# Masking an attention's probabilities on GpSimd and normalising its sums channel-major by way of DRAM

## The chip, the cores and the metric

The kernel runs on one core of one Trainium2 chip. The metric is device time in microseconds; lower is better.

## The reference

A layer norm, then causal attention with ALiBi slopes and a mixture of experts side by side, both added to the input. Shapes: x is 32 x 512 x 256; 16 heads of 16 channels; 8 experts of 1024 hidden channels, two of them per token.

```python
qkv = x @ w_attn.T                                   # x: 32, 512, 256
att = einsum('bhqd,bhkd->bhqk', q, k) / sqrt(16)
bias = where(rel <= 0, slopes * rel, -inf)           # rel = key - query
att = softmax(att + bias)
y = einsum('bhqk,bhkd->bhqd', att, v)
y = y @ w_proj.T
# out = x + attention(xn) + mixture_of_experts(xn)
```

Only the attention part is changed here.

## The kernel before

The program has three phases: attention, routing, experts. The attention phase handles one batch of 512 tokens per **turn** of a loop, 32 turns. A turn is cut into 24 **points** (POINTS): 8 pairs of heads by 3 units of each pair's score columns. At point k TensorE issues, in this order, `scores(k)` (L888, keys on partitions, queries in columns), `score_maxima` for the head pair four pairs ahead (L862, which runs over into the next batch), and `piece(k)` (L926), one of: a product for the next batch's q and k (points 1, 3, 5, 7), its values (9, 11), transposes of the finished y of the batch before (13, 15), its projection (17, 19), transposes of the normalised x of the batch after next (21, 23), the weighted sums of a group of four heads (points 8, 10, 14, 16, 20, 22, and 2, 4 of the next turn), and `turn_y` (12, 18, and 0, 6 of the next turn). The order on every engine is written out by hand; engines meet only at semaphores.

The causal mask is added on TensorE: for each 128-column diagonal tile four small bf16 matmuls with `maskT` add -2^100 (L899 in `scores`, L877 in `score_maxima`). `scores` and `score_maxima` exchange three PSUM pairs of banks, `units`, so two waits tie them to the other engines: `score_maxima` of point k waits for ScalarE's exp of point k-1, and `scores` of point k waits for VectorE's `maximum` of point k-2.

ScalarE runs the exps (`exps`, L721) and copies out of PSUM ahead of them at fixed points: `high_qk`, `keep_v`, `keep_xt`, `keep_yt`, `keep_y`, `keep_c`. VectorE runs `maximum`, `negate`, `low_qk`, the layer norm's `statistics`, `guess` and `scale_x`, `add_input`, and two reductions over a share of the experts' weights (`w_amax`).

`weighted_sums` (L903) multiplies `v_ones` (each head's 16 channels and 16 columns of ones) with the exps: `ps_y` holds for four heads 16 rows of sums and 16 equal rows of the softmax denominator, channels on partitions. `keep_y` copies it to SBUF, `turn_y` (L919) turns it back in four f32 transposes, and VectorE's `normalise` (L580) takes a reciprocal and scales, tokens on partitions. GpSimd's `split_y` (L468) splits the result into two f16 parts, 16 transposes (`transpose_y`, L841) turn them channel-major, ScalarE and VectorE (`keep_yt`) copy them to `yT`, and `project` (L852) multiplies.

GpSimd also does `place_v`, the inverse root of the layer norm (`root`) and `split_x`. All DMAs of this phase are issued by SP, in one hand-written order (L394): q and k go through DRAM to be stacked (`store_q`, `store_k`, `stack_qk`), and `rows_c` (L368) writes the maxima's rows into `q_st` in four DMAs per group.

Of the kernel before, what the change touches and what calls it, by code (L numbers as in the profile page):

```python
# [85 lines left out]
def attention_phase(nc, top, x, waT, wpT, wr, w1, w2, c_krows, c_ident, c_ident32, c_maskT, xhl_dram, acc_dram,  # L86
                    qk_dram, logits, scales):
# [6 lines left out]
    with ExitStack() as ctx:  # L94
# [21 lines left out]
        ident32 = sb("ident32", [P, P], F32)  # L116
# [20 lines left out]
        y_sums = sb("y_sums", [P, T], F32)  # L137
        y_rec = sb("y_rec", [P, NT, HPG], F32)
        y_nrm = sb("y_nrm", [P, NT, C], F32)
        y_hl = sb("y_hl", [P, 2, NT, C], F16)  # L140
# [20 lines left out]
        with nc.Block() as block:  # L161
            @block.sync
            def _(sp):
                sp.dma_start(xin[:], x_v[0]).then_inc(x_landed, 16)
                for dst, src in ((wa32[:], waT.rearrange("(c p) n -> p c n", p=P)),
                                 (wp32[:], wpT.rearrange("(c p) n -> p c n", p=P)),
                                 (wr32[:], wr.rearrange("(c p) n -> p c n", p=P)),
                                 (ident[:], c_ident), (ident32[:], c_ident32),
                                 (maskT[:].bitcast(U16), c_maskT)):
                    sp.dma_start(dst, src).then_inc(s_w, 16)  # L170
# [9 lines left out]
                sp.wait_ge(s_w, 6 * 16)  # L180

            @block.vector
            def _(dve):
                dve.memset(q_row[:], 0.0)
                dve.memset(scales[:, M_1:M_2 + 1], 0.0)
                dve.wait_ge(s_w, 6 * 16)
# [88 lines left out]
        exp_done = sem("exp_done")  # L275
        pv_ready = sem("pv_ready")
        y_kept = sem("y_kept")
        y_turned = sem("y_turned")
        y_rec_made = sem("y_rec_made")
        y_normed = sem("y_normed")  # L280
        y_split = sem("y_split")
        yt_ready = sem("yt_ready")
        yt_hi = sem("yt_hi")
        yt_lo = sem("yt_lo")
# [13 lines left out]
        Y_TURNED_AT = (13, 15)  # L298
        PROJECT_AT = (17, 19)
        X_TURNED_AT = (21, 23)  # L300
# [3 lines left out]
        def run_turns(eng, turn):  # L304

            turn(0, first=True)
            with eng.Fori(1, NB - 2) as i:
                turn(i)
            turn(NB - 2, norm=False)
            turn(NB - 1, norm=False, front=False)  # L310
# [19 lines left out]
        with nc.Block() as block:  # L330
            @block.sync
            def _(sp):
# [35 lines left out]
                def rows_c(b, g):  # L368
                    sp.wait_ge(c_kept, 4 * b + g + 1)
                    n = 2 * NT  # L370
                    for s in range(2):
                        for part in range(2):
                            lo, at = 64 * s + ROW_MAX + part, (2 * s + part) * n
                            sp.dma_start(q_st[lo:lo + 1, 2 * g:2 * g + 2, :].rearrange("o m (t q) -> o (m t) q", q=P),
                                         c_rows[at:at + n, g % 2, :]).then_inc(c_in[g], 16)
# [18 lines left out]
                def turn(i, first=False, norm=True, front=True):  # L394
                    if not first:
                        stack_qk(i, 3)
                    if norm:
                        load_x(i + 2)
                    if not first:
                        load_res(i - 1)  # L400
                    load_share(i, first)
                    if front:
                        store_q(i + 1, 0)
                    rows_c(i, 1)
                    if front:
                        store_k(i + 1, 0)
                        stack_qk(i + 1, 0)
                        store_q(i + 1, 1)
                    rows_c(i, 2)
                    if front:  # L410
                        store_k(i + 1, 1)
                        stack_qk(i + 1, 1)
                    rows_c(i, 3)
                    if front:
                        stack_qk(i + 1, 2)
                    if not first:
                        store_acc(i - 1)
                    if front:
                        rows_c(i + 1, 0)
                    if norm:  # L420
                        store_xhl(i + 2)
# [3 lines left out]
                for h in range(2):  # L425
# [3 lines left out]
                    stack_qk(0, 2 * h + 1)  # L429
                rows_c(0, 0)  # L430
                store_xhl(1)
                run_turns(sp, turn)
                load_res(NB - 1)
                store_acc(NB - 1)
# [4 lines left out]
            def _(pool):  # L439
# [27 lines left out]

                def split_y(b):  # L468
                    if not first_batch(b):
                        pool.wait_ge(yt_ready, 2 * b)  # L470
                    pool.wait_ge(y_normed, 4 * b + 4)
                    apart(pool)
                    pool.tensor_copy(y_hl[:, 0], y_nrm[:]).then_inc(y_split, 1)
                    pool.wait_ge(y_split, 2 * b + 1)
                    pool.tensor_tensor(y_hl[:, 1], y_nrm[:], y_hl[:, 0], ALU.subtract).then_inc(y_split, 1)
# [9 lines left out]
                def turn(i, first=False, norm=True, front=True):  # L485
                    place_v(i)
                    if not first:
                        split_y(i - 1)
                    if norm:
                        root(i + 2)  # L490
                        split_x(i + 2)

# [3 lines left out]
                run_turns(pool, turn)  # L496
                split_y(NB - 1)

            @block.vector
            def _(dve):  # L500
# [79 lines left out]
                def normalise(b, g):  # L580
                    if g == 0 and not first_batch(b):
                        dve.wait_ge(y_split, 2 * b)
                    dve.wait_ge(y_turned, 4 * b + g + 1)
                    rows = ps_y[:].rearrange("p (t j s d) -> p t j s d", t=NT, j=HPG, s=2)
                    dve.reciprocal(y_rec[:], rows[:, :, :, 1, 0]).then_inc(y_rec_made, 1)
                    dve.wait_ge(y_rec_made, 4 * b + g + 1)
                    dve.scalar_tensor_tensor(  # L587
                        y_nrm[:, :, g * HPG * HD:(g + 1) * HPG * HD].rearrange("p t (j d) -> p t j d", j=HPG),
                        rows[:, :, :, 0, :], sc(Y_SC),
                        y_rec[:].rearrange("p t (j o) -> p t j o", o=1).to_broadcast([P, NT, HPG, HD]),  # L590
                        ALU.mult, ALU.mult).then_inc(y_normed, 1)

                def keep_yt(b):
                    dve.wait_ge(yt_ready, 2 * b + 2)
                    dve.tensor_copy(yT[:, 1], ps_m[:].bitcast(F16).rearrange("p (c t) -> p c t", c=NC)
                                    ).then_inc(yt_lo, 1)
# [11 lines left out]
                def evacuate(i, k, first, front):  # L608

                    if front:  # L610
                        if k == 0:
                            keep_xt(i + 1)
# [5 lines left out]
                    if not first:  # L618
                        if k == 1:
                            normalise(i - 1, 2)  # L620
                        if k == 7:
                            normalise(i - 1, 3)
                        if k - 1 == Y_TURNED_AT[1]:
                            keep_yt(i - 1)
                        if k - 1 in PROJECT_AT:
                            add_input(i - 1, PROJECT_AT.index(k - 1))
                    if k in (13, 19):
                        normalise(i, (13, 19).index(k))

                def between(i, k, norm):  # L630

                    if norm:
                        if k in (5, 6, 9, 10):
                            statistics(i + 2, (5, 6, 9, 10).index(k))
                        if k == 10:
                            guess(i + 2)
                        if k in (14, 15, 16, 17):
                            scale_x(i + 2, (14, 15, 16, 17).index(k))
# [11 lines left out]
                def turn(i, first=False, norm=True, front=True):  # L650
# [21 lines left out]
                keep_logits(0)  # L672
                for pr in range(LEAD):
# [5 lines left out]
                normalise(NB - 1, 2)  # L679
                normalise(NB - 1, 3)  # L680
                keep_yt(NB - 1)
# [4 lines left out]
            def _(act):  # L686
# [4 lines left out]

                def keep_yt(b):
                    act.wait_ge(yt_ready, 2 * b + 1)
                    act.activation(yT[:, 0], ps_m[:].bitcast(F16).rearrange("p (c t) -> p c t", c=NC), ACT.Copy
                                   ).then_inc(yt_hi, 1)
# [16 lines left out]
                def keep_c(b, g):  # L712

                    if g >= 2:
                        act.wait_ge(c_in[g - 2], 64 * (b + 1))
                    elif not first_batch(b):
                        act.wait_ge(c_in[g + 2], 64 * b)
# [14 lines left out]
                def keep_y(b, g):  # L732
                    act.wait_ge(pv_ready, 4 * b + g + 1)
                    if g or not first_batch(b):
                        act.wait_ge(y_turned, 4 * b + g)
                    act.activation(y_sums[:], ps_y[:], ACT.Copy).then_inc(y_kept, 1)

                def evacuate(i, k, first, norm, front):
# [6 lines left out]
                    if not first:  # L745
                        if k == 5:
                            keep_y(i - 1, 3)
                        if k - 1 == Y_TURNED_AT[0]:
                            keep_yt(i - 1)
# [5 lines left out]
                def turn(i, first=False, norm=True, front=True):  # L755
# [14 lines left out]
                keep_yt(NB - 1)  # L770

            @block.tensor
            def _(pe):
# [22 lines left out]
                def transpose_x(b, part, has_y):  # L796
# [3 lines left out]
                    elif has_y:  # L800
                        pe.wait_ge(p_kept, 2 * (b - 3) + 2)
# [39 lines left out]
                def transpose_y(b, part, front):  # L841

                    if part:
                        pe.wait_ge(yt_hi, b + 1)
                    elif front:
                        pe.wait_ge(v_kept, 2 * (b + 2) + 2)
                    else:
                        pe.wait_ge(p_kept, 2 * b)
                    pe.wait_ge(y_split, 2 * b + part + 1)
                    transpose_rows(y_hl[:, part]).then_inc(yt_ready, 1)  # L850

                def project(b, n):  # L852
# [866 lines left out]
```

## Time and profile before

| | us |
|---|---|
| median of 3 runs | 2709.19 (2707.69 to 2711.93) |
| the profiled execution | 2709.11 |
| its span | 2707.3 |
| PE, DVE, ACT, POOL busy | 2426.1, 1854.1, 1651.7, 612.2 |
| a middle turn of the attention loop | 44.45 |
| from the last keep_y to the end of the last add_input | 13.4 |

The profile gives times in microseconds from the span's start. PE is TensorE, PEld its weight loads, DVE VectorE, ACT ScalarE, POOL GpSimd, SP the queue from which the DMAs are issued; L12 is line 12 of the kernel. In brackets stands how long an engine was idle just before, and who ended it. The attention phase ends at about 1513 us; the rest, routing and experts, is not touched by the change.

### The profile page before, as it was taken

To read this page: it belongs to the slowest core of one execution; us is meant where nothing else is said; L and a number is where in the kernel's file an instruction comes from. 1 tells how busy PE (TensorE), PEld (TensorE's weight loads), DVE (VectorE), ACT (ScalarE), POOL (GpSimd) and SP (SyncE) were. 2 spreads that over 40 slices of the span, in tenths; PEclk is the share of its full clock that TensorE was granted. 3 is DMA by queue.
4 is the path that set the end of the run, shared out by engine and by line. 5 is a ranking of instruction groups with operands and counts; after the bars stand their busy time and mean duration, and the time that the engine had idled before them with its cause. 6 is when DMAs were issued, how large, how long until landed. Compare 5 with 4: busy or idle time off the path is not lost. (4 is left out here: it accounts for less than half of the span.)

```text
span 2707.3 us, 83601 instructions
## 1 busy us (share of the span) xinstructions
PE 2426.1 (90%) x31108; PEld 1616.0 (60%) x31108; DVE 1854.1 (68%) x3399; ACT 1651.7 (61%) x2455; POOL 612.2 (23%) x935
## 2 busy tenths in 40 slices
PE   2799999999999999999999129999989998999991
PEld 1455555555655555555555117777767776777771
DVE  3788888888888888888887584455544554555442
ACT  1576666666666666766667336666656665666660
POOL 2022222121222222222221000032322322223224
PEclk9899999999999999999999659999999999999996
DMA  2334343434343434343442551243333343334434
GB/s 89 111 116 147 115 144 118 145 113 150 111 146 111 152 115 144 118 144 122 136 132 74 167 164 54 60 126 123 120 114 115 118 130 103 123 118 120 128 91 142
DMA packets 261512, 329.51 MB, mean 122 GB/s; under 512 B 36138, under 2 KB 217946, under 8 KB 261210
## 3 DMA queue, kind: packets, MB, share of 16 engines
q1 hardware_dynamic: 249060, 293.70, 33.3%
q0 software_dynamic: 12288, 33.57, 4.3%
q8 instruction: 110, 1.80, 0.3%
q14 instruction: 54, 0.44, 0.1%
HBM read 204.41 MB, written 121.63 MB: 120 GB/s over the span
## 5 line engine op out<-in xcount | busy, mean ns | idle before, releaser
L564 DVE TENSOR_REDUCE maxima<-units 128x2 f32<-128x768 f32 (+3 forms) x1024 | 815.9, 819 | 137.1 <-PE units L877 132.6
L729 ACT ACTIVATE probs<-units,scales 128x1024 f32<-128x1024 f32 (+1 forms) x768 | 742.6, 969 | 268.5 <-PE units L899 268.0
L1423 ACT ACTIVATE relu<-ps_h,b1s,scales 128x320 f32<-128x320 f32 x512 | 316.1, 617 | 310.3 <-PE ps_h L1561 306.8
L1561 PE MATMUL ps_h<-xb,w1s 128*128 128x320 f16 x3072 | 503.0, 300 | 1.1 <-DVE xb L1448 0.7
L1383 POOL DMA_INDIRECT yg<-y_scratch,rows_q x256 | 271.7, 1061 | 902.3 <-DMA y_scratch<-yo 482.4
L1574 PE MATMUL ps_o<-w2s,hs 128*128 128x256 f16 x3072 | 419.4, 273 | 7.2 <-DVE yo L1475 7.2
L1465 DVE TENSOR_TENSOR hs<-relu,hs 128x640 f16<-128x640 f32 x256 | 209.3, 824 | 306.9 <-ACT hs L1423 306.9
L1561 PEld LDWEIGHTS ps_h<-xb,w1s 128*128 128x128 f16 x3072 | 295.4, 98 | 103.5 <-ACT hs L1423 1.1
L1574 PEld LDWEIGHTS ps_o<-w2s,hs 128*128 128x128 f16 x3072 | 299.0, 98 | 73.8 <-DVE yo L1475 9.9
L913 PE MATMUL ps_y<-probs,v_ones 128*32 128x512 f32 (+3 forms) x4096 | 330.2, 440 | 1.0 <-DVE y_nrm L587 1.0
L1423 ACT ACTIVATE hs<-ps_h,b1s,scales 128x320 f16<-128x320 f32 x512 | 311.8, 609 | 0.0
L871 PE MATMUL units<-k_st,q_st 51*128 51x384 f16 (+3 forms) x2048 | 284.3, 300 | 24.7 <-ACT probs L729 18.9
L894 PE MATMUL units<-q_st,k_st 53*128 53x512 f16 (+3 forms) x2048 | 295.8, 304 | 4.8 <-DMA q_st<-c_rows 4.1
L899 PE MATMUL units<-maskT 64*128 64x64 bf16 (+1 forms) x4096 | 229.4, 202 | 0.0
L1544 PE MATMUL ps_x<-place,xg 128*128 128x320 f16 x1024 | 165.1, 305 | 64.1 <-DMA xg<-xhl_scratch 49.4
L899 PEld LDWEIGHTS units<-maskT 64*128 64x128 bf16 x4096 | 189.7, 96 | 50.2 <-issue 0.4
L877 PEld LDWEIGHTS units<-maskT 64*128 64x128 bf16 x4096 | 181.6, 95 | 51.9 <-issue 1.0
L778 PE MATMUL ps_m<-xT,wa 128*128 128x512 f16 x768 | 191.4, 386 | 20.4 <-DVE xT L540 13.8
L1487 DVE SCALAR_TENSOR_TENSOR spare<-yg,weight,spare 128x256 f32<-128x256 f32 x256 | 106.9, 479 | 146.7 <-DMA spare<-acc_scratch 113.0
L894 PEld LDWEIGHTS units<-q_st,k_st 53*128 53x128 f16 x2048 | 98.3, 93 | 182.6 <-issue 124.1
L877 PE MATMUL units<-maskT 64*128 64x64 bf16 x4096 | 202.0, 189 | 0.0
L913 PEld LDWEIGHTS ps_y<-probs,v_ones 128*32 128x32 f32 x4096 | 107.8, 109 | 113.9 <-issue 79.0
(141 smaller groups left out, 2726.5 us busy)
## 6 DMA issues: line engine op xcount, KB each, us to landing
qk_scratch<-qk_rows SPq DMA_DIRECT2D x128, 256.0 KB, 2.3
xg<-xhl_scratch SPq DMA_DIRECT2D x64, 512.0 KB, 3.9
q_st<-qk_scratch SPq DMA_DIRECT2D x256, 96.0 KB, 2.2
k_st<-qk_scratch SPq DMA_DIRECT2D x256, 96.0 KB, 2.2
xin<-x SPq DMA_DIRECT2D x32, 512.0 KB, 4.3
xhl_scratch<-xhl SPq DMA_DIRECT2D x32, 512.0 KB, 2.6
qk_scratch<-qk_rows SPq DMA_DIRECT2D x128, 128.0 KB, 2.0
w_share<-w SPq DMA_DIRECT2D x64, 256.0 KB, 5.0
```

Of the source, the lines that this page charges most:

```text
L564: last = dve.tensor_reduce(maxima[:, g % 2, :, at_q:at_q + 1].rearrange("p s o -> p (s o)"), units[:, M_SLOT[r], :, at:at + n], AX.X, ALU.max)
L729: act.activation(probs[:, g % 2, 2 * jj:2 * jj + 2, r * T:r * T + size], units[:, S_SLOT[r], :, 0:size], ACT.Exp, scale=sc(S_INV)).then_in ...
L871: pe.matmul(units[:, M_SLOT[r], s, at:at + n], q_st[rows, pr, qt * P:n], k_st[rows, pr, 0:n], start=True, stop=False, skip_group_check=True)
L877: last = pe.matmul(units[:, M_SLOT[r], s, key:key + P // 2], maskT[rows, 0, half], maskT[rows, 1, half, half * (P // 2):(half + 1) * (P // ...
L894: pe.matmul(units[:, S_SLOT[r], s, at:at + size], k_st[rows, pr, kt * P:(kt + 1) * P], q_st[rows, pr, kt * P:T], start=True, stop=False, s ...
L899: last = pe.matmul(units[:, S_SLOT[r], s, at:at + n], maskT[rows, 1, half], maskT[rows, 0, half, 0:n], start=False, stop=(half == 1), skip ...
L913: last = pe.matmul(ps_y[32 * j:32 * j + 32, kt * P:T], v_ones[:, kt, g * HPG + j, :], probs[:, g % 2, j, P_OFF[kt]:P_OFF[kt] + T - kt * P] ...
L1383: pool.indirect_dma_start(yg[:, k, j], None, y_dram[odd], bass.IndirectOffsetOnAxis(ap=rows_q[:, k, bb, j:j + 1], axis=0)).then_inc(yg_lan ...
L1423: last = act.activation(dst, ps_h[:, k % H_BANKS, 0:GS], ACT.Relu, bias=b1s[:, e, m:m + 1], scale=sc(UP_SC))
L1465: dve.tensor_tensor(hs[:, half, 1, at:at + 2], relu[:, at:at + 2], hs[:, half, 0, at:at + 2], ALU.subtract).then_inc(h_lo, 1)
L1561: last = pe.matmul(ps_h[:, k % H_BANKS, 0:GS], w1s[:, l, c, e, at:at + P], xb[:, r, c, e].rearrange("p b s -> p (b s)"), start=(n == 0), s ...
L1574: last = pe.matmul(ps_o[:, t, 0:C], hs[:, half, l, k, lo:hi], w2s[:, r, half * MH + k, e], start=(half == 0 and k == 0 and n == 0), stop=( ...
```

## The change

Three edits.

1. Masks. `scores` adds the mask on TensorE for pair 0 alone; after the exps GpSimd sets the entries above the diagonal to zero with `affine_select`, four selections per group of four heads, each over 4 x 128 columns of 128 partitions. `weighted_sums` waits for them (`masked`). `score_maxima` keeps its masks.
2. Normalisation. `turn_y`, `normalise` on VectorE, `transpose_y` and both `keep_yt` go. `keep_y`'s result is stored to DRAM (`store_y`); `load_y` brings back the denominators as 128 x 64 and the sums channel-major; VectorE takes the reciprocal (`reciprocals`, point 10), `store_rec` and `load_rec` bring it back spread over 16 channels each, and GpSimd multiplies and splits straight into `yT`.
3. Order. The transposes of x move to points 15 and 17, the projection to 19 and 21; the layer norm's statistics to 0 to 3, its scaling to 9 to 11; x is loaded three batches ahead. `rows_c` issues two DMAs per group instead of four. TensorE waits for `p_kept` at each turn's end. SP's order is new.

```diff
-        Y_TURNED_AT = (13, 15)
-        PROJECT_AT = (17, 19)
-        X_TURNED_AT = (21, 23)
+        X_TURNED_AT = (15, 17)
+        PROJECT_AT = (19, 21)
+        STATISTICS_AT = (0, 1, 2, 3)
+        SCALE_AT = (9, 10, 10, 11)
+        RECIPROCALS_AT = 10
...
                 def rows_c(b, g):
                     sp.wait_ge(c_kept, 4 * b + g + 1)
-                    n = 2 * NT
+                    n = 4 * NT
                     for s in range(2):
-                        for part in range(2):
...
+                        sp.dma_start(q_st[lo:lo + 2, 2 * g:2 * g + 2, :].rearrange("l m (t q) -> l (m t) q", q=P),
+                                     c_rows[s * n:(s + 1) * n, g % 2, :]).then_inc(c_in[g], 16)
+
+                def store_y(b, g):
+                    sp.wait_ge(y_kept, 4 * b + g + 1)
+                    sp.dma_start(y_raw[b, g], y_sums[:, g % 2]).then_inc(y_stored[g % 2], 16)
+
+                def load_y(b):
+                    for n in range(2):
+                        sp.wait_ge(y_stored[n], 32 * (b + 1))
...
+                    parts = y_raw[b].rearrange("g (j s d) t -> s d (g j) t", j=HPG, s=2)
+                    sp.dma_start(sums[:], parts[1, 0].rearrange("h (e t) -> h e t", e=P // NH)).then_inc(sums_in, 16)
+                    if not first_batch(b):
+                        sp.wait_ge(y_split, 2 * b)
+                    for c in range(NC):
+                        values = y_raw[b, 2 * c:2 * c + 2].rearrange("g (j s d) t -> s (g j) d t", j=HPG, s=2)[0]
+                        sp.dma_start(y_cols[:, c], values).then_inc(y_in, 16)
+
+                def store_rec(b):
+                    sp.wait_ge(y_rec_made, b + 1)
+                    sp.dma_start(rec_dram[b].rearrange("h (e t) -> (h e) t", e=P // NH), y_rec[:]).then_inc(rec_stored, 16)
+
+                def load_rec(b):
+                    sp.wait_ge(rec_stored, 16 * (b + 1))
...
+                    for c in range(NC):
+                        heads = rec_dram[b, HALF * c:HALF * c + HALF].rearrange("(h o) t -> h o t", o=1)
+                        sp.dma_start(y_recs[:, c], heads.to_broadcast([HALF, HD, T])).then_inc(recs_in, 16)
...
     # SP: the order of one turn
     stack_qk(i, 3)
     load_res(i - 1)
+    rows_c(i, 1)
     load_share(i, first)
     store_q(i + 1, 0)
+    store_y(i - 1, 3)
     store_k(i + 1, 0)
+    load_y(i - 1)
     stack_qk(i + 1, 0)
     store_q(i + 1, 1)
     rows_c(i, 2)
     store_k(i + 1, 1)
+    store_rec(i - 1)
+    store_y(i, 0)
+    load_rec(i - 1)
     stack_qk(i + 1, 1)
     rows_c(i, 3)
+    store_y(i, 1)
     stack_qk(i + 1, 2)
+    store_xhl(i + 2)
     rows_c(i + 1, 0)
+    load_x(i + 3)
     store_acc(i - 1)
+    store_y(i, 2)
...
+                def normalise(b):
+                    pool.wait_ge(y_in, 16 * NC * (b + 1))
+                    pool.wait_ge(recs_in, 16 * NC * (b + 1))
+                    pool.tensor_tensor(y_cols[:], y_cols[:], y_recs[:], ALU.mult).then_inc(y_normed, 1)
...
+                    pool.tensor_copy(yT[:, 0], y_cols[:]).then_inc(y_split, 1)
+                    pool.tensor_tensor(yT[:, 1], y_cols[:], yT[:, 0], ALU.subtract).then_inc(y_split, 1)
+
+                def mask(b, g, r):
+                    pool.wait_ge(exp_done, POINTS * b + (2 * g + 1) * UNITS + r + 1)
+                    for kt in SCORE_TILES[r]:
+                        own = probs[:, g % 2, :, P_OFF[kt]:P_OFF[kt] + P]
+                        pool.affine_select(out=own, in_=own, pattern=[[0, HPG], [1, P]], compare_op=ALU.is_ge, fill=0.0,
+                                           base=0, channel_multiplier=-1).then_inc(masked, 1)
...
     # GpSimd: the order of one turn
+    mask(i, 0, 0)
+    mask(i, 0, 1)
     place_v(i)
+    mask(i, 0, 2)
     root(i + 2)
+    masks(i, 1)
     split_x(i + 2)
+    normalise(i - 1)
+    split_y(i - 1)
+    masks(i, 2)
+    masks(i, 3)
...
+                def reciprocals(b):
+                    dve.wait_ge(sums_in, 16 * (b + 1))
...
+                    dve.reciprocal(y_rec[:], sums[:]).then_inc(y_inverse, 1)
+                    dve.wait_ge(y_inverse, b + 1)
+                    dve.tensor_scalar(y_rec[:], y_rec[:], sc(Y_SC), None, ALU.mult).then_inc(y_rec_made, 1)
...
                 def weighted_sums(b, g, part):
                     if part == 0:
                         pe.wait_ge(exp_done, POINTS * b + 2 * (g + 1) * UNITS)
+                        pe.wait_ge(masked, NT * (NG * b + g) + 2)
...
-                            pe.wait_ge(y_normed, 4 * b + g)
+                            pe.wait_ge(y_kept, 4 * b + g)
+                    else:
+                        pe.wait_ge(masked, NT * (NG * b + g) + NT)
```

## Rows read from the trace of the kernel before

**Rows 1.** The page, busy us, share of the span, instructions of each engine.
```profile
PE 2426.1 (90%) x31108; PEld 1616.0 (60%) x31108; DVE 1854.1 (68%) x3399; ACT 1651.7 (61%) x2455; POOL 612.2 (23%) x935
```

**Rows 2.** Busy time by stretch: a middle turn; the last turn.
```profile
842.75:887.20 44.45, 43.56 (x656) 25.98 (x653) 38.76 (x76) 30.66 (x40) 10.56 (x21) 1.00 0.39 131
...
1460.85:1494.00 33.15, 28.58 (x443) 16.42 (x447) 18.55 (x34) 23.42 (x31) 4.21 (x3) 1.00 0.19 62
```

**Rows 3.** TensorE's timeline in one turn: start us, us, line, out<-in.
```profile
845.29 0.34 PE L894 MATMUL units<-q_st,k_st 53*128 53x384 f16 x2
...
849.08 0.25 PE L899 MATMUL units<-maskT 64*128 64x64 bf16 x4
...
849.16 0.33 PE L871 MATMUL units<-k_st,q_st 51*128 51x384 f16 x2
...
849.60 0.66 PE L923 MATMUL ps_y<-ident,y_sums 128*128 128x128 f32 x4
...
850.19 0.34 PE L894 MATMUL units<-q_st,k_st 53*128 53x384 f16 x2
...
850.70 0.28 PE L871 MATMUL units<-k_st,q_st 51*128 51x256 f16 x2
...
852.38 0.23 PE L885 MATMUL units<-ident,c_hl 128*32 128x128 f16 x1
...
860.58 0.39 PE L894 MATMUL units<-q_st,k_st 53*128 53x512 f16 x2
...
874.04 0.23 PE L885 MATMUL units<-ident,c_hl 128*32 128x128 f16 x1
...
880.03 0.39 PE L871 MATMUL units<-k_st,q_st 51*128 51x512 f16 x2 [0.47 <-ACT probs L729]
...
883.43 1.46 PE L778 MATMUL ps_m<-xT,wa 128*128 128x512 f16 x6 [0.39 <-DVE xT L540]
```

**Rows 4.** Groups by line, 800 to 1220 us: busy, mean ns, idle before.
```profile
L729 ACT ACTIVATE probs<-units,scales 128x1024 f32<-128x1024 f32 (+1 forms) x226 | 219.1, 969 | 76.8 <-PE units L899 76.7
...
L475 POOL TENSOR_TENSOR y_hl<-y_nrm,y_hl 128x1024 f16<-128x1024 f32 x10 | 21.3, 2133 | 0.8
...
L587 DVE SCALAR_TENSOR_TENSOR y_nrm<-ps_y,scales,y_rec 128x256 f32<-128x256 f32 x38 | 18.4, 484 | 1.3
...
L793 PE MATMUL ps_m<-ident,y_hl 128*128 128x128 f16 x152 | 11.8, 220 | 0.0
...
L482 POOL COPY v_ones<-v_next 128x1024 f32<-128x1024 f32 x10 | 10.4, 1036 | 161.3 <-PE ps_y L913 161.3
...
L694 ACT ACTIVATE yT<-ps_m 128x1024 f16<-128x1024 f16 x10 | 10.2, 1015 | 0.0
...
L585 DVE RECIPROCAL y_rec<-ps_y 128x16 f32<-128x16 f32 x38 | 9.3, 246 | 0.0
...
L595 DVE COPY yT<-ps_m 128x1024 f16<-128x1024 f16 x9 | 6.2, 684 | 0.0
```

**Rows 5.** Timeline of ScalarE in point 6, TensorE in the last turn.
```profile
848.96 0.69 ACT L702 ACTIVATE qk_rows<-ps_m,scales 128x512 f16<-128x512 f32 x1 [0.82 <-PE ps_m L778]
...
849.54 1.11 ACT L729 ACTIVATE probs<-units,scales 128x1024 f32<-128x1024 f32 x1
...
1464.96 0.28 PE L871 MATMUL units<-k_st,q_st 51*128 51x256 f16 x2 [0.47 <-ACT probs L729]
```

**Rows 6.** DMA issues by line: KB each, us to landing.
```profile
qk_scratch<-qk_rows SPq DMA_DIRECT2D x128, 256.0 KB, 2.3
...
x_res<-x SPq DMA_DIRECT2D x32, 512.0 KB, 5.1
```

**Rows 7.** Timeline of SP's queue in one turn.
```profile
843.25 2.72 SPq L374 DMA_DIRECT2D q_st<-c_rows  x4
```

**Rows 8.** Timeline of the attention phase's tail.
```profile
1497.86 0.60 ACT L736 ACTIVATE y_sums<-ps_y 128x512 f32<-128x512 f32 x1 [5.14 <-PE ps_y L913]
...
1510.55 0.75 DVE L604 SCALAR_TENSOR_TENSOR acc<-ps_m,scales,x_res 128x512 f32<-128x512 f32 x1 [1.58 <-PE ps_m L778]
```

More of the change, by code:

```diff
@@ L432, in _ @@
                 run_turns(sp, turn)
+                store_y(NB - 1, 3)
+                load_y(NB - 1)
                 load_res(NB - 1)
+                store_rec(NB - 1)
+                load_rec(NB - 1)
                 store_acc(NB - 1)
@@ L578, in negate @@
                                              ALU.mult, ALU.subtract).then_inc(c_split, 1)
[L580 to L596, printed above, removed]
+                def reciprocals(b):
+                    dve.wait_ge(sums_in, 16 * (b + 1))
+                    if not first_batch(b):
+                        dve.wait_ge(rec_stored, 16 * b)
+                    dve.reciprocal(y_rec[:], sums[:]).then_inc(y_inverse, 1)
+                    dve.wait_ge(y_inverse, b + 1)
+                    dve.tensor_scalar(y_rec[:], y_rec[:], sc(Y_SC), None, ALU.mult).then_inc(y_rec_made, 1)
                 def add_input(b, n):
@@ L648, in between, with turn @@
                         dve.tensor_tensor(scales[:, M_1:M_2 + 1], scales[:, M_1:M_2 + 1], w_amax[:], ALU.max)
-                def turn(i, first=False, norm=True, front=True):
+                def turn(i, first=False, ahead=True, norm=True, front=True):
                     for k in range(POINTS):
@@ L753, in evacuate, with turn @@
                         keep_y(i, (11, 17, 23).index(k))
-                def turn(i, first=False, norm=True, front=True):
+                def turn(i, first=False, ahead=True, norm=True, front=True):
                     for k in range(POINTS):
@@ L839, in values, with project @@
                                  lambda r, c: wa[:, r, c, 2 * C:3 * C]).then_inc(v_ready, 1)
[L841 to L852, printed above, removed]
+                def project(b, n, norm, front):
                     if n:
@@ L944, in piece, with turn @@
                             weighted_sums(b, g, (k - SUMS_AT[g]) // 2)
-                        over = SUMS_AT[g] + 4
-                        if over < POINTS and k == over and not (late and first):
-                            turn_y(b, g)
-                        if over >= POINTS and k == over - POINTS and not first:
-                            turn_y(i - 1, g)
-                def turn(i, first=False, norm=True, front=True):
+                def turn(i, first=False, ahead=True, norm=True, front=True):
                     for k in range(POINTS):
```

202 lines of the change are left out of this document (101 added, 101 removed).

## The prediction

> **What bounds the kernel now.** The page's busy shares name TensorE [rows 1]. The windows by stretch say where: one turn of the attention loop (one batch) takes 44.45 us, TensorE is busy for 43.56 of it, VectorE for 38.76, ScalarE for 30.66, GpSimd for 10.56 [rows 2]. The change touches the attention phase alone, so I cost one turn and multiply. Last I read TensorE's own timeline for what each piece costs and, above all, for what would end TensorE's wait if a piece were gone.
>
> A turn is 24 points. At each, TensorE does scores(k), score_maxima(k) and at most one piece. Two handoffs tie the engines: score_maxima(k) may start only when exp(k-1) is done, and scores(k) only when maximum(k-2) is done. The piece and scores(k) are what covers exp(k-1). Today every point has a piece, so nearly all of it is covered.
>
> **What TensorE loses.** One set of four mask matmuls runs from 849.08 to 849.16: 0.08 us [rows 3]. 7 of 8 pairs lose 4 sets each: 28 x 0.08 = 2.24 us a turn. turn_y takes 849.60 to 850.19, 0.59 us; four are 2.36. The 16 transposes of y_hl are 11.8 us for 152, so 1.24 us a turn [rows 4]. Together 5.8 us. Two waits of TensorE (0.39 us for xT in point 1, 0.47 for an exp in point 23, each with its restart [rows 3]) could also go. If TensorE alone set the time, the turn would be 44.45 - 5.8 - 1.0 and some shorter waits like that of 0.1 ahead of 850.70, about 37 us.
>
> **What the others lose and gain.** VectorE loses four pairs of reciprocal and scaling (0.246 + 0.484, about 0.70 with their overlap) and one copy of 0.68 [rows 4], gains a reciprocal of 64 columns and a small scaling. Neither is in the trace; the nearest rows are the reciprocal of 16 columns, 0.25, and and with 48 more columns at the copies' 1 ns each 0.3; both together I take as 0.5, bounds 0.4 and 1.0. Sum 38.76 - 3.5 + 0.5 = 35.8 us. ScalarE loses one copy of 1.02 us: 29.6. Neither is above 37, but they aren't free to run ahead.
>
> **Where the gain goes.** After the change points 0, 6, 12, 13, 18 and 23 have no piece. Take point 6 to 7: the copy high_qk runs on ScalarE at 848.96, exp(6) behind it at 849.54 for 1.11 us, and score_maxima(7) starts at 850.70, 0.05 us after it [rows 3, 5]. turn_y lies under that exp; take it out and score_maxima(7) still starts when exp(6) ends. The same shows in the last turn, which has few pieces: TensorE stands 0.47 us for an exp [rows 5], and its 33.15 us hold 28.58 of matmuls [rows 2]. So I walk the turn from the start of scores(4), with exps of 1.11, 1.11 and 0.68 (three times their mean of 0.969, less the two long ones [rows 4, 5]), keep_y 0.60 [rows 8], high_qk and keep_v 0.69, keep_xt 1.02 (the same form as the yT copy [rows 4]), 0.05 us from an engine's end to its successor's start and the pieces as today (1.4 for six products, 1.65 and 0.79 for the weighted sums, 0.55 for eight transposes). Today's starts are those of [rows 3].
>
> - Points 4 to 7: today 845.29 to 852.38 = 7.09. New: exp(4) ends 1.54 (0.07 earlier, no masks ahead of it), score_maxima(5) 1.59, piece to 3.37; high_qk to 4.17, exp(6) to 5.17, score_maxima(7) 5.22, piece to 6.90. Gain 0.19 of the 1.2 removed.
> - Points 8 to 11: today 8.20, new 8.04. score_maxima(11) waits for exp(10), which is behind keep_v.
> - Points 12 to 19: today 13.46, new 12.66. First two points without piece, with keep_v and the exps back to back: score_maxima(13) and (14) wait 1.0 and 0.5. Then the xT pieces stand here in place of yT's, and keep_xt (1.02) now lies ahead of exp(16): score_maxima(17) waits 0.8; score_maxima(19) 0.8.
> - Points 20 to 3: today 15.70 (874.04 to the next turn's 889.74), new 15.0. Point 21 gets longer by 0.8: the projection (1.42) in place of eight transposes (0.55). The two old waits, a turn_y and point 23's transposes go; but score_maxima(23), (0) and (1) wait for exps (0.2, 0.5, 0.4), and scores(1) waits 0.3 more for maximum(23), since both w_amax reductions and add_input stand ahead of it on VectorE.
>
> Sum 6.90 + 8.04 + 12.66 + 15.0 = 42.6 us. VectorE's maxima fit elsewhere with 0.1 to 0.5 us to spare.
>
> **GpSimd.** It must hold 10.56 + 2.13 (the product, as the two-operand row of 2133 ns for 1024 columns) + 16 selections over 512 columns. No row shows a selection. By the copy (1036 ns for 1024 columns) it is 0.52, by the two-operand row 1.07 [rows 4]. It reads one tile and writes one, but compares as well: I take 0.7, ends 0.5 and 1.1. Sum 24 us of 42.6 (31 at 1.1). On the same clock (scores(4) = 0), at 1.1: root ends 10.9, the selections of group 1 end 16.4, split_x 19.7, normalise 21.9, split_y 25.4; project asks at 26.2. Group 2's first two selections end 27.7; its weighted sums ask at 28.3. So nothing waits up to 1.1. Beyond it each 0.1 delays split_y by 0.5 and group 2 by 0.7: at 1.5 us the turn is 44.5 and the gain is gone.
>
> [...]
>
> **DMA.** The chain is keep_y(3) at 2.1, store, load of the sums, reciprocal in point 10, store, broadcast load, product. A landing is 2.3 us for such a store [rows 6]; two hops bring the sums in at 7.7, asked at 11.5; the reciprocals are made at 12.2, stored 14.6, back at 17.3 (SP is held until then by store_y(0) at 13.6); GpSimd asks at 18.2 to 19.7. SP's further work is ten issues of about 0.4 a turn for four stores, a load of sums, two of values, one store and two loads of reciprocals, less eight of the c_rows issues, 0.68 each, four in 2.72 us [rows 7] (the wider ones 0.7 to 1.4). Behind load_y in SP's queue stack_qk(0) still lands at 9.7, asked 15.2; behind load_rec rows_c(3) lands at 21.9, asked 24.3. Hidden, with 2 to 5 us of slack. The turn moves 2.1 MB more on today's 5.8 (131 GB/s x 44.45 us [rows 2]).
>
> **Ends.** 31 turn intervals x 1.85 = 57 us. The tail, from the last keep_y at 1497.86 to add_input's end at 1511.3 [rows 8], swaps two turns through ps_m (about 7 us) for four DMA hops (2.4 each), the product 2.1 and the bigger wait for SP: +10; the last turn loses a turn_y and normalise on its path, -2. Sum 2709.11 (the profiled execution) - 57 + 8 = 2660; that execution stands 0.08 us under the median, so the same number holds for it. That is 1.8% less.
>
> **Rivals.**
> - A: TensorE alone sets the turn at 37 us: 2709 - 231 + 8 = 2486; half of it would be about 2600. For it: 98% busy. Against: the exp handoffs in [rows 5]. Chance 0.14 (below 2625).
> - B: the recip chain or a late queue makes project wait. With every hop at 5.1 us, as x_res [rows 6], the reciprocals are back at 23 and project is 2.2 us late: turn 44.8, 2709 + 11 + 8 = 2728. A selection of 1.3 to 1.5 ends in the same place, 2690 to 2730. Chance 0.16.
> - C, the other side: the selection is slow. From 1.5 us on it decides. At 2.13, the duration of the longest row, GpSimd needs 10.56 + 2.13 + 34.1 + 1.5 of gaps = 48.3 us a turn, and the turn is that: 2709 + 119 + 8 = 2836. For it: a compare per element has no row. Chance 0.14. [...]
> - D: the new gaps let the granted clock fall. Against: the last turn, 86% busy with such gaps, stands at 1.00 [rows 2]. Chance 0.02.
> - Forecast, turns of 41.9 to 43.5 us: chance 0.54, own range 2630 to 2690.
>
> What a measurement can tell from no change is about 0.2%, 5 us. Faster takes the forecast, A and half of B: 0.76; within 0.2% 0.05; slower 0.19. The range from 2590 to 2728 leaves out C, D and the far part of A.
>
> **What would show it.** Turn 42.6 us with TensorE busy near 38; new TensorE waits for ACT L729-type exps at points 7, 13, 14, 17, 19, 0 and 1 of 0.4 to 1.0 us each; no wait of TensorE for GpSimd; a selection of 0.5 to 1.1 us; GpSimd 22 to 31 us a turn; the tail 8 to 10 us longer. A selection above 1.5 us, a wait of project for y_split, or turns under 41 us make me wrong.

## The result and the profile after

The changed kernel takes 2839.81 us (median of 4 runs, 2837.59 to 2850.15), the kernel before 2709.64 beside it: ratio 1.0486, interval 1.0463 to 1.0510. 4.9% slower, where 1.8% faster was forecast. The profiled execution is one of 2837.59 us.

The page of the changed kernel, busy time of each engine, answers to [rows 1]:

```profile
PE 2336.6 (82%) x26500; PEld 1464.7 (52%) x26500; DVE 1853.1 (65%) x3175; ACT 1621.9 (57%) x2423; POOL 996.5 (35%) x1479
```

TensorE lost 90 us of busy time and the kernel grew by 128. No engine took over as the bound, so the time must lie in waits. The windows of one turn, cut at the points where the prediction cut it (4 to 7, 8 to 11, 12 to 19, 20 to 3), and two short ones inside the third; columns as in [rows 2], the third figure from the end is the granted clock:

```profile
812.57:820.28 7.71, 6.05 (x74) 2.91 (x71) 7.00 (x18) 5.46 (x7) 4.93 (x15) 1.00 0.51 172
820.28:828.30 8.02, 7.74 (x98) 4.52 (x98) 7.07 (x12) 5.28 (x8) 3.34 (x9) 1.00 0.75 228
828.30:845.73 17.43, 11.78 (x150) 6.38 (x150) 12.00 (x18) 9.71 (x12) 11.18 (x10) 0.91 0.41 128
845.73:861.07 15.34, 14.46 (x193) 7.46 (x192) 13.55 (x23) 9.33 (x13) 3.08 (x5) 0.99 0.54 168
...
840.00:844.00 4.00, 0.94 (x5) 0.70 (x6) 3.50 (x6) 0.19 (x1) 2.87 (x5) 0.83 0.48 180
844.00:848.00 4.00, 4.00 (x34) 1.79 (x32) 1.98 (x2) 0.83 (x2) 0.00 (x0) 0.74 0.00 1
```

Forecast were 6.90, 8.04, 12.66 and 15.0. Of 5.9 us too many in this turn, points 12 to 19 hold 4.77: one place holds most of the error. TensorE's, VectorE's and GpSimd's timelines around it, in order of time, in the changed kernel:

```profile
837.09 0.62 PE L852 MATMUL ps_m<-ident,xhl 128*128 128x128 f16 x8
837.27 1.23 DVE L647 TENSOR_REDUCE maxima<-units 128x2 f32<-128x1024 f32 x1 [1.33 <-PE units L928]
838.40 2.12 POOL L536 TENSOR_TENSOR yT<-y_cols,yT 128x1024 f16<-128x1024 f32 x1
838.62 1.93 DVE L657 TENSOR_SCALAR c_hl<-maxima 128x16 f16<-128x16 f32 x1
839.36 0.22 PE L928 MATMUL units<-maskT 64*128 64x64 bf16 x4
840.59 0.55 DVE L660 SCALAR_TENSOR_TENSOR c_hl<-maxima,c_hl 128x16 f16<-128x16 f32 x1
841.06 1.28 DVE L647 TENSOR_REDUCE maxima<-units 128x2 f32<-128x768 f32 x2
842.25 0.68 DVE L623 COPY xT<-ps_m 128x1024 f16<-128x1024 f16 x1
843.06 2.74 PE L837 MATMUL ps_m<-wp,yT 128*128 128x256 f16 x12 [3.48 <-DVE xT L623]
```

Read it backwards. The projection shares the bank ps_m with the transposed x, so it waits until keep_xt (842.25) has emptied it. keep_xt could have run at 838.5, behind maximum(17) at 837.27; but in VectorE's order it stands behind negate and maximum(18). And the negate, 0.17 us before, took 1.93: it ends when GpSimd's subtraction ends at 840.52. TensorE stands 3.48 us, and the projection then runs at the lower level of the clock (granted 0.50, that is 1.2 GHz, from 843.1 to 845.7): 2.74 us for what takes 1.48 elsewhere in this trace. Over the phase the wait is the rule; who waited for the copy xT (us, times):

```profile
L623 DVE COPY xT<-ps_m x32: 675/676/692, 40.7 to 1521.3; 128x1024 f16<-128x1024 f16 x32
...
  PE ps_m L837: 80.4, 30
```

2.7 us each, 29 of them ahead of a turn's first projection (1.68 to 3.59 us). In 21 of 31 turns this projection then took over 2 us; below, such a one is called slow. The slow projections add some 27 us in all, an estimate from their durations less 1.48 us each.

y comes late in this turn as well. The reciprocals' store and load on SP's queue, and GpSimd's product:

```profile
825.94 0.34 SPq L404 DMA_DIRECT2D rec_scratch<-y_rec  x1
827.86 1.58 SPq L413 DMA_DIRECT2D y_recs<-rec_scratch  x2
834.80 2.36 POOL L527 TENSOR_TENSOR y_cols<-y_cols,y_recs 128x1024 f32<-128x1024 f32 x1 [2.06 <-DMA y_recs<-rec_scratch]
```

The store landed 1.8 us after its issue, but the product could start only 5.4 us after the loads' issue had ended (829.44). The groups by line of the changed kernel, where [rows 4] has those of before:

```profile
L544 POOL TENSOR_SCALAR_AFFINE_SELECT probs<-probs 128x512 f32<-128x512 f32 x512 | 314.2, 637 | 716.7 <-ACT probs L791 716.5
...
L527 POOL TENSOR_TENSOR y_cols<-y_cols,y_recs 128x1024 f32<-128x1024 f32 x32 | 75.4, 2355 | 84.4 <-DMA y_recs<-rec_scratch 71.3 <-issue 13.2
...
L657 DVE TENSOR_SCALAR c_hl<-maxima 128x16 f16<-128x16 f32 x128 | 46.7, 365 | 9.9
...
L607 DVE TENSOR_SCALAR rstd<-rstd 128x4 int32<-128x4 int32 x32 | 28.8, 900 | 1.1
```

Before, the last two were 175 and 170 ns on the mean. The selection is 0.64 us, and GpSimd idles ahead of it for the exps. The time happens to be rival C's (2836), but only by coincidence: rival C's condition was a selection of 2.13 us.

The tail of the changed kernel (keep_y; reciprocals; product; projection), beside [rows 8]:

```profile
1621.95 0.60 ACT L798 ACTIVATE y_sums<-ps_y 128x512 f32<-128x512 f32 x1 [2.52 <-PE ps_y L970]
...
1627.74 0.33 SPq L404 DMA_DIRECT2D rec_scratch<-y_rec  x1
1633.24 1.27 SPq L413 DMA_DIRECT2D y_recs<-rec_scratch  x2
1639.26 2.34 POOL L527 TENSOR_TENSOR y_cols<-y_cols,y_recs 128x1024 f32<-128x1024 f32 x1 [18.95 <-DMA y_recs<-rec_scratch]
...
1650.29 0.75 DVE L677 SCALAR_TENSOR_TENSOR acc<-ps_m,scales,x_res 128x512 f32<-128x512 f32 x1 [1.58 <-PE ps_m L837]
```

29.1 us from the keep_y to the end of the last addition, against 13.4. The sum for the profiled executions: place_v starts at 92.8 in turn 0 and at 1587.0 in turn 31, so a turn is 48.20 us on the mean; 31 x (48.20 - 44.45) = +116, the tail +16, the stretch behind the attention phase -11 (1182.3 against 1193.5 us), the first and last turns the remaining 7.

### The profile page after: what moved, and what is told of

Same layout as the page of the kernel before. It is cut to its first block and busy times, and to the rows that moved or that the text cites. A ratio compares the mean times of both kernels' runs of the same rounds, so it can differ in the third digit from the quotient of the medians.

```text
span 2835.9 us, 76052 instructions
## 1 busy us (share of the span) xinstructions
PE 2336.6 (82%) x26500; PEld 1464.7 (52%) x26500; DVE 1853.1 (65%) x3175; ACT 1621.9 (57%) x2423; POOL 996.5 (35%) x1479
## 5 line engine op out<-in xcount | busy, mean ns | idle before, releaser
L791 ACT ACTIVATE probs<-units,scales 128x1024 f32<-128x1024 f32 (+1 forms) x768 | 734.8, 967 | 295.2 <-PE units L945 274.5
L544 POOL TENSOR_SCALAR_AFFINE_SELECT probs<-probs 128x512 f32<-128x512 f32 x512 | 314.2, 637 | 716.7 <-ACT probs L791 716.5
L970 PE MATMUL ps_y<-probs,v_ones 128*32 128x512 f32 (+3 forms) x4096 | 359.1, 471 | 1.3 <-ACT probs L791 1.3
L922 PE MATMUL units<-k_st,q_st 51*128 51x384 f16 (+3 forms) x2048 | 291.7, 307 | 81.1 <-ACT probs L791 70.1
L945 PE MATMUL units<-q_st,k_st 53*128 53x512 f16 (+3 forms) x2048 | 280.1, 308 | 58.4 <-DVE maxima L647 47.2
L928 PEld LDWEIGHTS units<-maskT 64*128 64x128 bf16 x4096 | 185.6, 97 | 81.0 <-issue 10.2
L837 PE MATMUL ps_m<-wp,yT 128*128 128x256 f16 x768 | 121.4, 321 | 108.7 <-DVE xT L623 77.8
L945 PEld LDWEIGHTS units<-q_st,k_st 53*128 53x128 f16 x2048 | 81.8, 94 | 238.0 <-issue 117.5
```

The costliest lines, as they stand in the source:

```text
L544: pool.affine_select(out=own, in_=own, pattern=[[0, HPG], [1, P]], compare_op=ALU.is_ge, fill=0.0, base=0, channel_multiplier=-1).then_inc ...
L791: act.activation(probs[:, g % 2, 2 * jj:2 * jj + 2, r * T:r * T + size], units[:, S_SLOT[r], :, 0:size], ACT.Exp, scale=sc(S_INV)).then_in ...
L837: last = pe.matmul(out, left(l, c), right(r, c), start=(n == 0), stop=(n == len(terms) - 1), skip_group_check=True)
L922: pe.matmul(units[:, M_SLOT[r], s, at:at + n], q_st[rows, pr, qt * P:n], k_st[rows, pr, 0:n], start=True, stop=False, skip_group_check=True)
L928: last = pe.matmul(units[:, M_SLOT[r], s, key:key + P // 2], maskT[rows, 0, half], maskT[rows, 1, half, half * (P // 2):(half + 1) * (P // ...
L945: last = pe.matmul(units[:, S_SLOT[r], s, at:at + size], k_st[rows, pr, kt * P:(kt + 1) * P], q_st[rows, pr, kt * P:T], start=True, stop=p ...
```

## The experiments

Differences below are medians against the kernel before in the same series. "Changed" is the changed kernel, at +130 us. Mean turns come from place_v's first and last start in the profiled execution, as above. The runs are called e1 to e11. "First projection" is that of point 19, the first of a turn's two.

**e1: selections alone, on the kernel before.** The masks go from scores to GpSimd; the way of y stays.

```
+ mask(i, 0, 0); mask(i, 0, 1)        # GpSimd, affine_select, as in the changed kernel
  place_v(i)
...
- maskT matmuls of scores for pr > 0
```

> The kernel before with the GpSimd selections alone; the normalisation by turn_y and the points of all pieces stay. Theory L (a VectorE instruction that only reads and writes SBUF stands until GpSimd's running instruction ends; in the changed kernel this makes the negate of point 17 2.1 us longer, with it keep_xt and project late, and TensorE's clock falls in that wait): nothing waits for a late keep_xt here and every point keeps its piece, so the turn falls by most of the masks' 2.24 us: 42.3 to 44.0 us, total 2640 to 2695. Rival S (the selections or the weighted sums' waits for them are the cost): turn above 45.5, total above 2745. Rival D (the reciprocals' way through DRAM is late and holds project): as L, since that way isn't here.

Measured 2694.82 us, ratio 0.9945 (0.9927 to 0.9963), -17 us. A middle turn (800.08 to 844.25) is 44.17 us for 44.45: 2.24 us of TensorE's work gone, 0.28 us of time gained. From 800 to 1220 us the weight loads of `score_maxima` waited 30.5 us for exps where it was 7.2: the handoffs took the rest, as the prediction had it. The attention phase ends 7.8 us earlier; the other half of the gain lies behind it, in code that the edit doesn't touch. The small VectorE operations lengthen here too, negate's first from 175 to 233 ns.

**e2: the sums' new way alone.** The changed kernel with its masks back on TensorE and no selection.

```
- for kt in SCORE_TILES[r]: pool.affine_select(...)
+ maskT matmuls of scores for all pairs
```

> The changed kernel with the masks back on TensorE for all pairs and no selection: normalisation by DRAM alone. Theory L: the negate of point 17 still meets split_y, project(0) still waits 2 to 3.5 us for keep_xt and the clock still falls; the masks cost up to 2.2 us more in covered points: turn 47 to 49.5, total 2810 to 2890. Rival S: the loss is gone, turn 42.5 to 45, total below 2750. Rival D: turn as now, 47 to 49, total 2810 to 2880, but TensorE's wait in point 19 ends with GpSimd's split, not with VectorE's copy.

2819.42 us, ratio 1.0396 (1.0369 to 1.0423), +108, in theory L's range. The selections aren't the cause; without them, and with the masks back on TensorE, 22 us of 130 come back. Rival D's range holds this time too, and its sign is there in part: ahead of the first projection 19 waits end with keep_xt (57.6 us) and 12 with GpSimd's split (23.5 us).

**e3: keep_xt directly behind maximum(17).** The changed kernel, one line moved on VectorE.

```
  maximum(*head, r)                     # k = 17
+ keep_xt(i + 2)
  negate(head[0], head[1] // 2)
...
- keep_xt(i + 2)                        # was behind maximum(18)
```

> The changed kernel with VectorE's keep_xt directly behind the maximum of point 17, ahead of the negate and of point 18's maximum. Theory L: keep_xt ends 3 us earlier, project(0) starts when split_y ends; its wait falls from 3.5 us to 0.8 to 1.5, and the projection runs at the full clock (1.48 instead of 2.74 us): turn 44 to 46, total 2715 to 2775. Rival D: y is what comes last, so nothing moves: 2830 to 2850. Rival S: nothing moves, 2830 to 2850.

2745.40 us, ratio 1.0137 (1.0119 to 1.0156), +34: three quarters of the loss gone. Its timeline:

```profile
838.46 0.68 DVE L623 COPY xT<-ps_m 128x1024 f16<-128x1024 f16 x1
839.06 1.57 DVE L657 TENSOR_SCALAR c_hl<-maxima 128x16 f16<-128x16 f32 x1
840.66 0.55 DVE L660 SCALAR_TENSOR_TENSOR c_hl<-maxima,c_hl 128x16 f16<-128x16 f32 x1
```
```profile
840.65 1.48 PE L838 MATMUL ps_m<-wp,yT 128*128 128x256 f16 x12 [1.01 <-POOL yT L536]
```

The negate still stands, but nothing on the path is behind it. What is left is y itself, 1.0 us late here and 22.2 us over 27 turns, the second delay that the first had covered. 5 first projections are slow instead of 21.

**e4: negate later.** The changed kernel, point 17's negate behind point 19's maximum; keep_xt stays behind maximum(18).

> The changed kernel with the negate of point 17 behind point 19's maximum; keep_xt keeps its place behind point 18's maximum. Theory L: the two instructions of the negate no longer meet split_y ahead of keep_xt, which ends 2 us earlier; project(0)'s wait falls by 1.5 to 2 us and the clock's fall gets shorter: turn 45 to 46.5, total 2745 to 2800. Rival: only the order (keep_xt behind two maxima) and not the standing instruction makes it late, so moving 0.35 us of work gives at most 0.4 us a turn: 2825 to 2840. Rivals D and S: no change, 2830 to 2850.

2771.41 us, ratio 1.0212 (1.0173 to 1.0252), +60. In the changed kernel this negate takes 1.7 us on the mean (both instructions, 29 turns) ahead of keep_xt. Taking it away recovers 71 us, and TensorE waits 0.92 us for xT, in nearly every turn the same, where it waited 2.7. So maximum(18) ahead of keep_xt costs 0.9 of the 2.7 us and the negate 1.8. The rival (at most 0.4 us a turn) is ruled out. Two projections of this trace also show what such a wait does to the clock:

```profile
856.97 1.48 PE L839 MATMUL ps_m<-wp,yT 128*128 128x256 f16 x12 [0.92 <-DVE xT L623]
...
947.92 2.74 PE L839 MATMUL ps_m<-wp,yT 128*128 128x256 f16 x12 [0.92 <-DVE xT L623]
```

The same wait stands before either level, so the length of this wait alone doesn't decide.

**e5: GpSimd busy for nothing, on the kernel before.** Six subtractions a turn on tiles that nobody reads.

```
+ for n in range(6):                    # GpSimd, behind split_x
+     pool.tensor_tensor(idle[:, 0], idle[:, 0], idle[:, 1], ALU.subtract)
```

> The kernel before with six f32 subtractions of 1024 columns per turn on GpSimd, behind split_x, on tiles that nothing else reads; nothing waits for them. Theory L (VectorE instructions that read and write SBUF alone stand until GpSimd's running instruction ends): the negate of point 23 falls among them and takes 1 to 2 us for its first instruction and up to 2 for its second, in place of 0.17 each, the maxima (which read PSUM) stay as they are, and the turn gets longer by 0.3 to 2.5 us: total 2715 to 2790. Rival (the negates' 2 us in the changed kernel come from DMA traffic or from another engine): the small instructions stay at 0.17 to 0.18 us, total 2705 to 2715.

2732.01 us, ratio 1.0070 (1.0054 to 1.0087), +21. The groups of this kernel:

```profile
L574 DVE TENSOR_REDUCE maxima<-units 128x2 f32<-128x1024 f32 x256 | 312.6, 1221 | 24.9 <-PE units L887 20.6
...
L584 DVE TENSOR_SCALAR c_hl<-maxima 128x16 f16<-128x16 f32 x128 | 43.6, 341 | 9.9
L587 DVE SCALAR_TENSOR_TENSOR c_hl<-maxima,c_hl 128x16 f16<-128x16 f32 x128 | 24.4, 191 | 4.4
```

No instruction waits for these subtractions' results, yet the negate doubles on the mean (175 to 341 ns), and the one that falls among them takes 0.82 us; reductions from PSUM keep 1221 ns. So it is the overlap with GpSimd that makes a VectorE instruction stand, if it works on SBUF alone. It stands for what is left of the running one: this negate starts at 805.32, the subtraction running then started at 803.75 and ended at 806.10, the negate ended at 806.14. In all 31 long cases it ended 0.03 us behind the subtraction. Its second instruction started at 806.17, in the gap before the next subtraction (806.25), and hardly stood. Both being shorter than forecast follows from where they fell.

**e6: guess earlier, on top of keep_xt first.** guess moves from point 4 to point 3, away from GpSimd's place_v.

> The kernel with keep_xt first, and guess moved from point 4 to the end of point 3, where GpSimd stands idle. Theory L: guess's last two instructions fall from 0.48 and 0.95 us to 0.17 each, and TensorE's waits in point 7 (0.97 for a maximum, 0.65 for low_qk) shrink: turn 44.2 to 44.9 against 45.17, total 2712 to 2738. Rival (point 7's waits are the exp handoff anyway and the standing is hidden): turn within 0.1 of 45.17, total 2738 to 2752.

2742.63 us, ratio 1.0118 (1.0097 to 1.0138), +32: missed. guess's instructions took 0.17 us again, and from the start of exp(4) to that of exp(8) it takes 7.33 us on the mean, the same as in the kernel before, where e3 takes 8.16. But the projection still waits for y, 48.0 us in 30 turns for 22.2 in e3, and after a wait of 1.73 us it ran in 2.74 us. What is gained ahead of that wait is given back at it.

**e7: reciprocals earlier, on top of both.**

```
- RECIPROCALS_AT = 10
+ RECIPROCALS_AT = 8
...
+ store_rec(i - 1)                      # SP
  rows_c(i, 2); store_k(i + 1, 1)
- store_rec(i - 1)
- store_y(i, 0)
  load_rec(i - 1)
+ store_y(i, 0)
```

> As the one with the earlier guess, and the reciprocals at point 8 instead of 10, their store ahead of rows_c(2) and their load ahead of store_y(0) in SP's order. The reciprocals should be back 2 us earlier, so GpSimd's split ends 2 us earlier, project(0) no longer waits (1.0 us now) and the negate of point 17 meets only selections (0.4 to 0.6 us each) and not the 2.1 us subtraction. Theory L: turn 43.0 to 44.2, total 2680 to 2715 (the tail's 18 us stay). Rival (the exp handoffs alone set points 12 to 19): turn within 0.2 of the former one.

2695.95 us (10 runs, 2694.66 to 2715.44), ratio 0.9957 (0.9941 to 0.9973), -15: slightly faster than before. The profiled execution took 2706.99 us, near the upper end; its turn is 44.03. Its timeline:

```profile
820.06 2.13 POOL L536 TENSOR_TENSOR yT<-y_cols,yT 128x1024 f16<-128x1024 f32 x1
```
```profile
820.82 0.68 DVE L623 COPY xT<-ps_m 128x1024 f16<-128x1024 f16 x1
821.41 0.80 DVE L657 TENSOR_SCALAR c_hl<-maxima 128x16 f16<-128x16 f32 x1
```
```profile
822.24 1.48 PE L838 MATMUL ps_m<-wp,yT 128*128 128x256 f16 x12 [0.25 <-POOL yT L536]
```

y is still late in 22 turns, by 17.6 us in all; the wait is not gone as expected. And the gain isn't the attention phase's alone: in the profiled execution this phase ends 7.5 us later than before (1521.4 for 1513.9), and the stretch behind it is 9.5 us shorter.

**e8 and e9: the two delays taken apart.** Is the order of keep_xt the cause, or the negate that stands? First the reciprocals' move alone on the changed kernel (so that the split ends before the negate starts), then e7's kernel with keep_xt put back.

> Edit: the changed kernel with its reciprocals in point 8 instead of 10 and their store and load each one issue earlier in SP's queue; keep_xt and guess stay where they are. Theory L (VectorE's instructions on SBUF alone stand until GpSimd's running one ends; negate of point 17 holds keep_xt, keep_xt holds project): the product and split_y end some 3 us earlier, so that they miss or just touch negate of point 17; negate then stands 0.2 to 0.8 us rather than 1.9, project waits under 1.5 us: turn 44.5 to 45.8 us (from 48.0), total 2720 to 2765, over half of what e7 gained on the changed kernel. Rival R (it is the place of keep_xt in VectorE's order alone that matters, and the place of the reciprocals only counts once keep_xt is early): 2810 to 2840, turn 47 to 48.

> Edit: e7_rec_early with keep_xt put back behind maximum(18), so that guess and the reciprocals are early and keep_xt is late. Theory L: the split ends before or at the start of negate of point 17, keep_xt comes one maximum (0.7 to 1.3 us) later than in e7: 2700 to 2745. Rival R (the order of keep_xt is the main thing): above 2790.

2809.85 us (1.0368, 1.0350 to 1.0385), +100, and 2801.64 us (1.0344, 1.0327 to 1.0362), +92. Both miss theory L's range, and e9 falls into rival R's; e8 stands at its lower edge. Two negates with what follows, first of e8, then of e9:

```profile
832.10 0.34 DVE L657 TENSOR_SCALAR c_hl<-maxima 128x16 f16<-128x16 f32 x1
832.48 0.17 DVE L660 SCALAR_TENSOR_TENSOR c_hl<-maxima,c_hl 128x16 f16<-128x16 f32 x1
832.64 1.29 DVE L647 TENSOR_REDUCE maxima<-units 128x2 f32<-128x768 f32 x2
833.85 0.68 DVE L623 COPY xT<-ps_m 128x1024 f16<-128x1024 f16 x1
```
```profile
862.19 0.57 DVE L657 TENSOR_SCALAR c_hl<-maxima 128x16 f16<-128x16 f32 x1
862.80 0.55 DVE L660 SCALAR_TENSOR_TENSOR c_hl<-maxima,c_hl 128x16 f16<-128x16 f32 x1
863.27 1.28 DVE L647 TENSOR_REDUCE maxima<-units 128x2 f32<-128x768 f32 x2
864.47 0.67 DVE L623 COPY xT<-ps_m 128x1024 f16<-128x1024 f16 x1
```

And e8's projection behind the first:

```profile
834.66 1.48 PE L837 MATMUL ps_m<-wp,yT 128*128 128x256 f16 x12 [1.59 <-DVE xT L623]
```

In this turn of e8 y was ready at 830.1, the negate hardly stood, and TensorE waits 1.59 us all the same. The order costs this much by itself. But only 2 of 29 negates are like it: on the mean this negate takes 1.06 us in e8, 1.68 in e9 and 1.69 in the changed kernel, for 0.35 undisturbed, and the waits for xT follow it: 2.06, 2.75 and 2.68 us. With e4's 0.92 us and no negate, all four fit one sum within 0.05 us: 0.9 for maximum(18), what the negate takes, and 0.1 for the handoff. So e9 doesn't show the order alone: its guess is early (exp(4) to exp(8) 7.33 us for e8's 8.47), and the negate stands as long as in the changed kernel, against the condition of its theory. Putting keep_xt first removes both parts at once, 97 us from the changed kernel and 107 us from e9 to e7; the reciprocals' move is worth 30 us (to e8) and 47 us (e6 to e7).

**e10: all four moves.** e7's kernel with the negate behind point 19's maximum.

> Edit: e7_rec_early and, besides, the negate of point 17 behind point 19's maximum. Theory L: what VectorE still stands behind GpSimd in point 17 (0.80 + 0.55 us rather than 0.17 + 0.18) is gone or meets only selections; project is no longer held at all: turn 43.2 to 43.7 us, total 2678 to 2700. Rival E (what is left is the waits for exps alone, which VectorE doesn't set): 2690 to 2705, no change from e7.

2704.14 us, ratio 0.9982 (0.9972 to 0.9991), -5; turn 43.79. Theory L misses, rival E's range holds. No gain from it: what e7 has left isn't VectorE's standing in point 17.

**e11: the tail.** e7's kernel with load_res(NB - 1) ahead of the last store_y.

> Edit: e7_rec_early and, after the last turn only, the load of x_res (512 KB) ahead of the last store of the sums instead of behind the loads of the values, so that it no longer travels beside the last reciprocals. In e7 and in the changed kernel the last reciprocals' way (5.5 us for the store, 6.0 us for the load, against 1.8 us at the median of such issues) made the tail 16 to 18 us longer than before. Theory Q (the tail's hops are long because this load shares the queues): tail 4 to 8 us shorter, total 2686 to 2694. Rival N (these hops are long for another reason, the values' own loads or the engines' wait for one another): tail within 2 us of e7's, total 2693 to 2700.

2700.81 us (2691.34 to 2701.34), ratio 0.9960 (0.9946 to 0.9973). In the trace the tail is 26.1 us against e7's 28.8. The issue of the last load of reciprocals, behind their store's landing, came 3.3 us after the store's and not 5.1, the load itself stayed near 5. So the load of x_res explains 1.8 us of the long hops and no more; the rest of the 2.7 is the clock of the second projection (1.48 us for 2.74), less 0.3 us by which the load took longer. Neither Theory Q's 4 to 8 us nor rival N's 2 holds. The median shows no gain over e7.

## Why the prediction was wrong

**The step that failed** is "VectorE's maxima fit elsewhere with 0.1 to 0.5 us to spare". It was walked for TensorE and ScalarE, VectorE was only summed up, and so three things were missed.

1. The order. keep_xt's second half is VectorE's, behind the negate and maximum(18), and the projection of point 19 needs its bank. Before, the piece behind the transposes of x was a point further off in the next turn: TensorE waited 0.39 us for xT [rows 3]. Priced at 0. Measured: 0.9 us of wait for maximum(18) (e4) and 0.35 for the negate undisturbed, together with the handoff about half of the mean wait of 2.7 us.
2. VectorE stands while GpSimd runs. Priced at nothing. The negate of point 17 took 1.69 us on the mean for 0.35, so 1.3 us a turn ahead of keep_xt, the other half of that wait. In the turn shown VectorE was busy for 39.6 us, not 35.8. guess took 1.1 us longer in point 4 (0.48 and 0.95 for 0.17 each), and e6 shows that this is the 0.8 us by which points 4 to 7 were too long. The Trainium skill (SBUF — State Buffer, Who interferes with whom) says that copies, casts and tensor_scalar on SBUF can take a port pair that VectorE shares with GpSimd, and that an instruction with two SBUF inputs contends too where GpSimd's reads SBUF; whoever issues first keeps the pair for its whole instruction, and tensor_reduce never contends. The traces agree: the negate took up to 2.04 us and in e5 ended with GpSimd's running instruction, the maxima stayed at 1220 ns. That rule was the one to weigh against a change that adds 12 us of GpSimd work to a turn.
3. y itself. The reciprocals were to be back 17.3 us after scores(4); GpSimd's wait for them ended at 834.80, 22.2 us after it. split_y ended at 27.95 instead of by 25.4, and the projection asked at 27.0. This is rival B's effect, by one hop: the stores took 2.1 and 1.8 us and the load of the sums 2.2, near the 2.3 forecast, and only the load of the reciprocals came near x_res's 5.1 us [rows 6]. It is 0.8 us a turn once keep_xt is early (e3, 22.2 us in 27 turns).

How much of the 130 us each is worth depends on what is removed first: the negate alone 71 us (e4), the order and the negate together 97 (e3), the reciprocals 30 to 47. These overlap and don't add up.

**The clock** (rival D, 0.02) did fall, as a follower of these waits: 0.83 and 0.74 in the two windows around the projection, where a turn of before had 1.00. Some 27 us of the loss are projections at the lower level, and with the waits shortened 5 first projections are slow for 21 (e3, e4). The last turn [rows 2], which spoke against it, had waits of 0.5 us; nothing there spoke for one of 3.5.

**What was right.** TensorE's work gone doesn't shorten a point whose exp isn't covered: points 8 to 11 took 8.02 us for 8.04, points 20 to 3 15.34 for 15.0, and e1 turned 2.24 us of matmuls into 0.28. Rival A has no support. The selection, 0.64 for 0.7, and the product, 2.36 for 2.13, were sized well.

**The tail** was priced at +10 and the last turn at -2; measured +16 for the tail, and the first and last turns added 7. The tail's hops for the reciprocals were 5.5 and 6.0 us, not 2.4.

**Left open.** With keep_xt and the reciprocals early (e7) a turn is still 44.0 us and not 42.6. Of these 1.4 us the waits for y that remain are 0.6 and the slow projections 0.2; for the rest no run names a cause. Why the load of the reciprocals takes so long isn't shown either. And the unchanged work behind the attention phase takes 1182 us in the changed kernel for 1193 before; no run tells why, and what e1 and e7 gained on the kernel before is in part this.

## What to carry to other kernels

When a piece moves, walk the order of every engine that empties its buffer, not only of the engine that gains: the last copy ahead of the next user of a shared bank belongs first in its engine's order. Before giving GpSimd work, list VectorE's instructions on SBUF alone that fall into it, and what is queued behind each. And when two delays lie one behind the other, look over all turns at what each wait is made of, not at one turn or at the total alone: here the order and the standing negate were about half each, and one move that took both away looked like a proof for the order.

## What the runs showed that was not expected

A VectorE instruction of 0.17 us can take 1.93 while GpSimd runs one of 2.12, and the same overlap with idle subtractions made 0.82 of it: each time it ended when GpSimd's running instruction did. Equal waits of TensorE (0.92 us) were followed by the projection at either level of its clock, 1.48 or 2.74 us. A selection over 512 columns costs 0.64 us, four in a row 0.60 each.
